# Contracting 128 rows in every pass of the k and v products, with zeros in the padded rows

### What does this kernel compute?

```python
q = (layernorm(x) @ q_w + q_b)           # contracts 256 features
kv = (ctx @ kv_w + kv_b)                 # contracts 192 features: 128 + 64
k, v = kv[..., :256], kv[..., 256:]      # per head of 16 features
x = x + (softmax(q @ k.T / 4) @ v) @ proj_w + proj_b
logits = layernorm(x) @ gate_w + gate_b  # top 3 of 64 experts per token
x = x + sum_over_top3(gate * (gelu(xf @ w1[e] + b1[e]) @ w2[e] + b2[e]))
```

### What was edited?

The second chunk of the k and v products is contracted over all 128 rows. Rows 64 to 127 of that chunk in wk, wv and both buffers of c_parts are filled with zeros once, at the start, by VectorE: it zeroes the unused rows of cT and copies them into both parts of the four tensors. Later writes to c_parts touch rows 0 to 63 of the chunk only, so the zeros stay. The memset and the copies stand ahead of the subtractions that make the second parts of the weights, and TensorE's first wait on the weights counts them too.

```diff
-        W_CONST = 12
+        W_CONST = 21
...
-                def product(o, left, right, rows2, first, second):
+                def product(o, left, right, first, second):
 
                     passes = [(c, a, b) for c in range(2) for a, b in PART_PAIRS]
                     for i, (c, a, b) in enumerate(passes):
-                        k = rows2 if c else P
-                        last = mm(o, left[0:k, a, c, first], right[0:k, b, c, second], start=(i == 0), stop=(i == len(passes) - 1))
+                        last = mm(o, left[:, a, c, first], right[:, b, c, second], start=(i == 0), stop=(i == len(passes) - 1))
                     return last
 
-                def project(w, src, rows2, done):
+                def project(w, src, done):
                     for half in range(2):
-                        last = product(wa_ps[:, half], w, src, rows2, slice(half * P, (half + 1) * P), slice(0, S))
+                        last = product(wa_ps[:, half], w, src, slice(half * P, (half + 1) * P), slice(0, S))
                     last.then_inc(done, 1)
...
-                        project(wq, x_parts, P, q_p)
+                        project(wq, x_parts, q_p)
...
-                        project(wk, c_parts[b0.parity], DC2, k_p)
+                        project(wk, c_parts[b0.parity], k_p)
...
-                            last = product(wa_ps[:, t], c_parts[b1_.parity], wv, DC2, slice(t * P, (t + 1) * P), slice(0, D))
+                            last = product(wa_ps[:, t], c_parts[b1_.parity], wv, slice(t * P, (t + 1) * P), slice(0, D))
...
+            v.memset(cT[DC2:P, 1, :], 0.0).then_inc(const_d, 1)
             for parts, src in chunks:
                 v.tensor_copy(parts[0], src).then_inc(const_d, 1)
-            dve.wait_ge(const_d, len(chunks))
+            dve.wait_ge(const_d, 1 + len(chunks))
+            for padded in (wk, wv, c_parts[0], c_parts[1]):
+                for a in range(2):
+                    v.tensor_copy(padded[DC2:P, a, 1, :], cT[DC2:P, 1, :]).then_inc(const_d, 1)
             for parts, src in chunks:
                 v.tensor_tensor(parts[1], src, parts[0], ALU.subtract).then_inc(const_d, 1)
```

### What did one profiled run look like?

How to read it: one execution, slowest core, us unless ns; L and a number is a source line. 1 busy time by engine, 2 the same in 40 slices (tenths; PEclk the granted TensorE clock), 3 DMA queues, 4 the chain that set the end, 5 groups by cost and what they waited for, 6 DMA issues and landing times. The chain is left out here.

```text
span 1575.5 us, 34977 instructions
## 1 busy us (share of the span) xinstructions
PE 1360.9 (86%) x10319; PEld 1084.7 (69%) x10319; DVE 770.0 (49%) x2394; ACT 671.8 (43%) x1636; POOL 702.1 (45%) x1171
## 2 busy tenths in 40 slices
PE   3688898899899788888988988869899899999997
PEld 2466666666666566666666666559788799888886
DVE  2456677677678677667766766621111111111111
ACT  3255555555555455545545555513222222222222
POOL 4234545545545544544544453334443444443433
PEclk9999899899889989989988998969999999999999
DMA  5334544544534544543454444649999999999993
GB/s 123 97 92 121 135 110 123 136 110 127 142 105 128 140 107 117 124 131 102 124 132 114 117 115 110 216 146 322 306 286 303 304 301 346 298 328 308 300 314 86
DMA packets 220189, 281.47 MB, mean 179 GB/s; under 512 B 15472, under 2 KB 189168, under 8 KB 220144
## 3 DMA queue, kind: packets, MB, share of 16 engines
q1 hardware_dynamic: 207856, 262.03, 55.7%
q0 software_dynamic: 12288, 18.88, 5.6%
HBM read 227.90 MB, written 52.43 MB: 178 GB/s over the span
## 5 line engine op out<-in xcount | busy, mean ns | idle before, releaser
L873 DVE TENSOR_REDUCE mx<-sm_ps 128x2 f32<-128x512 f32 x512 | 341.8, 684 | 218.5 <-PE sm_ps L464 217.6
L759 ACT ACTIVATE prob<-st_ps 128x512 f32<-128x512 f32 x512 | 293.0, 593 | 180.9 <-PE st_ps L474 178.8
L464 PE MATMUL sm_ps<-k_stack,q_stack 96*128 96x256 bf16 x1024 | 216.6, 297 | 128.3 <-DMA k_stack<-k_dram 126.9
L1232 POOL DMA_INDIRECT out<-prob,idx_out x64 | 102.9, 1608 | 257.5 <-DMA out<-prob,idx_out 168.6
L464 PEld LDWEIGHTS sm_ps<-k_stack,q_stack 96*128 96x128 bf16 x1024 | 87.5, 104 | 184.1 <-issue 126.0
L474 PE MATMUL st_ps<-q_stack,k_stack 98*128 98x256 bf16 x1024 | 211.1, 290 | 0.7 <-ACT prob L759 0.5
L487 PE MATMUL av_ps<-prob,v_ones 128*32 128x256 f32 x2048 | 161.5, 440 | 0.0
L831 ACT ACTIVATE prob<-sm_ps,b1c 128x128 f32<-128x128 f32 x256 | 73.2, 369 | 185.3 <-PE sm_ps L679 185.3
L831 ACT ACTIVATE prob<-st_ps,b1c 128x128 f32<-128x128 f32 x256 | 73.2, 369 | 179.0 <-PE st_ps L679 179.0
L679 PEld LDWEIGHTS sm_ps<-prob,w1r 128*128 128x128 f32 x1024 | 122.1, 196 | 2.5 <-DVE prob L1046 0.9
L679 PE MATMUL sm_ps<-prob,w1r 128*128 128x128 f32 x1024 | 122.4, 279 | 0.5 <-DVE prob L1046 0.5
(11 more groups left out here) (155 smaller groups left out, 2347.1 us busy)
## 6 DMA issues: line engine op xcount, KB each, us to landing
w1r<-in_L_ffn_w SPq DMA_DIRECT2D x64, 1024.0 KB, 7.6
w2r<-in_L_ffn_w SPq DMA_DIRECT2D x64, 1024.0 KB, 5.7
q_dram<-q_parts SPq DMA_DIRECT2D x32, 384.0 KB, 2.7
k_dram<-k_parts SPq DMA_DIRECT2D x32, 384.0 KB, 2.7
q_stack<-q_dram SPq DMA_DIRECT2D x64, 192.0 KB
k_stack<-k_dram SPq DMA_DIRECT2D x64, 192.0 KB
rows_dram<-rows SPq DMA_DIRECT2D x32, 320.0 KB, 2.3
xb<-in_x SPq DMA_DIRECT2D x32, 256.0 KB, 9.3
```

The lines of the kernel that those rows point to most:

```text
L464: last = mm(sm_ps[h % 2][:, t], q_stack[p][0:ROWS, h, t * P:(t + 1) * P], k_stack[p][0:ROWS, h, :], start=True, stop=True)
L759: nc.scalar.activation(prob[quad % 2][:, s % 4], st_ps[s % 2][:], ACT.Exp, scale=float(HD) ** -0.5).then_inc(prob_s, 1)
L873: v.tensor_reduce(mx[b1_.parity][:, :, s], sm_ps[s % 2][:], AX.X, ALU.max).then_inc(mx_s, 1)
L1232: g.indirect_dma_start(out_rows[:, :], bass.IndirectOffsetOnAxis(ap=idx_out[p][:], axis=0), y[p], None, compute_op=ALU.add).then_inc(y_out ...
```

### What were the times without the change?

| | |
|---|---|
| time, median of 3 | 1589.41 us |
| profiled execution, span | 1575.5 us |
| loop over batches, then experts | 0 to about 1010 us, 1010 to 1575.5 us |
| 100 to 930 us: PE, DVE, ACT, POOL busy | 730.3, 579.7, 440.5, 404.7 us |
| 1010 to 1575.5 us: PE busy, share of the DMA engines | 502.6 us, 0.89 |
| L505, matmuls of the products | 384 each for q, k and v; of those 64 for k and 64 for v are listed with 64 rows |

### What was expected?

The prediction took the per-batch k_stack wait, ended by a chain that VectorE's work holds, as the bound. Gain 3 us minus 2 us added at the start made it 1 us faster: 1588 us, range 1577 to 1594.

### Did it help?

The edit cost 0.67% of the run time.

| | before | changed |
|---|---|---|
| time, median | 1594.31 us (19 runs, 1584.83 to 1604.19) | 1602.74 us (19 runs, 1595.21 to 1614.44) |
| ratio, 95% interval | 1 | 1.0067 [1.0043, 1.0091] |
| profiled execution, span | 1575.5 us | 1608.3 us |
| routing table ready (`slot_tok`), that is the end of the loop over batches | 1040.4 us | 1056.5 us |
| from there to the end (the experts) | 535.1 us | 551.8 us |

The change makes the kernel 0.67% slower. The profiled execution of before was faster than any of its 19 timed ones (a span of 1575.5 us, with the lowest time at 1584.83 us) and that of the changed kernel one of its slower ones, so their difference of 32.8 us overstates the change; what is to be explained is the 8.4 us between the medians, 10.7 us by the ratio. 16.1 us of the 32.8 lie in the loop.

A forecast was written before the change was run, and what follows sets the result against it.

The forecast's parts named there:

- The step that failed: Loop over batches: v's gain only lengthens the k_stack wait, VectorE holds k's chain; almost all of 43 us becomes idle TensorE.
- The size of the saving: k and v products in the loop: row-count switches cost 0.68 us per product, 43 us of TensorE time over 32 batches.
- The zero rows: Padded passes of the k and v products: zero rows cost nothing, since 256 columns pace a pass.
- VectorE holds the chain that leads to the store: `left` for k in the loop: no idle VectorE time before it in 54 instances, so VectorE's other work holds the chain.
- the strongest rival named: VectorE's work moves forward with TensorE; k's gain counts in 28 batches, 19 us, giving 1570 us; faster by over 0.5%: 0.19.
- The start: Before the weight subtractions: a memset and eight copies on VectorE add some 2 us on the path.
- The first batches: First four batches and the last, where VectorE has less to do: about five times 0.68, some 3 us gained.

### Why the prediction missed: the freed TensorE time moved transfers, not the end

The kernel was predicted to stay within 0.5% (1588 us, a 1 us gain); it became 0.67% slower, with a median of 1602.74 us against 1594.31.

**Main cause, as measured.** TensorE is spared about 1.4 us per batch. It ends its batch 1.1 us sooner after the store of k (7.61 instead of 8.69 us) and thereby releases the loads of the stacks' second halves 1.0 us sooner (7.07 instead of 8.05 us after the k store, means over the batches). They run into the first halves still in flight, on which every next batch waits: 2.11 MB instead of 1.76 have moved when the first scores start, and these start 13.10 us after the store instead of 12.26 (12.50 in a second trace of the kernel before). From the first scores to the next store it takes 17.63 us instead of 17.94 and 17.98. So the period grows from 30.20 and 30.48 us to 30.73, on average by 0.4 us, or about 11 us over 28 batches; the two traces of the kernel before differ by 0.28 us themselves. With the second halves (and the loads behind them) held back to 8.75 us, and nothing else changed, the changed kernel took 0.9994 [0.9957, 1.0032] of the time of before; held back to 9.95 us, 0.9948 [0.9909, 0.9988]. Over the six traces in which the second halves do not wait for the first, a release at 7.07, 7.70, 8.05, 8.07, 8.75 and 9.95 us went with first scores at 13.10, 12.82, 12.26, 12.50, 11.98 and 11.92 us, and with 2.11 MB moved falling to 1.47. The floor of 1.46 MB is what is issued ahead of the second halves: the store of k, q_stack and k_stack with 384 KB each, and the output with 256 KB.

**The step that failed** is the expectation that almost all of the saved time, that of the v product above all, only turns into idle TensorE ahead of the wait and changes nothing else. It took the landing of the stacks as fixed once their own issue was fixed. The issue was indeed fixed: k_stack follows the store by 4.46 us in both (means). But the landing depends on what else is in flight, and TensorE, off the critical path, decides when that starts. The wait grew by 1.9 us per batch: 1.1 us because TensorE was done sooner, as predicted, and 0.8 us because the stacks landed later, which the prediction had at nothing. The rows for this were in the trace of before: the second half's q_stack was issued at 728.57 us, 4.8 us ahead of the first scores at 733.40 us, and the waits of the issuing queue name TensorE's exponential scores as the last releaser, 27 times for 30.0 us. The question left out was what a faster TensorE triggers.

**What held.** (1) The size of the saving: the v product took 1.51 us to the next load after the change, as q does (1.53), where a product with 64 rows in half of its passes had taken 2.21. The zero rows added nothing: in the k product of the kernel before, matmuls of 64 and of 128 rows took 322 ns each in the mean. The Trainium skill, "TensorE: Matmul & The Clock Gate", section "Why this matters for your kernels", says that a single matmul of 32 rows takes the same time as one of 128 rows; the trace agrees for 64 rows against 128, with these 322 ns. (2) VectorE holds the chain that leads to the store: ScalarE's first part of k came 12.77 us after the first scores instead of 13.59, but `left` only at 14.48 instead of 14.71, and all of that 0.23 us had been won earlier in the batch: the q product began 7.21 us after the first scores instead of 7.44. So the strongest rival named, that the k product's gain counts in full for 1570 us, was rightly held unlikely. That holds for the 0.7 us of one product: a TensorE that is faster from the first scores on does bring the store forward, as told below. (3) The start: a first transpose 1.9 us later, where some 2 us were expected.

**What was too small or missing.** The first batches gained less than the 3 us assumed. The first scores came 1.8 us late (44.68 us), the second batch's still 0.3 us late (73.42 against 73.12), and by the third it was 3.3 us (103.74 against 100.43) in these two traces: the collision is there from the beginning.

**The rival that fell.** That padding costs the 0.67% by itself, through its rows, the clock or the start (1.9 us of it), cannot be: with the second halves held back the same padded matmuls with the same start made the kernel as fast as before or faster. Nor did the clock suffer on the way: from the first transposes of xn to the q product the changed kernel took 6.38 us, before 6.67 (6.75 in the second trace), and from 130 to 940 us the granted clock was 0.89, in the two traces of the kernel before 0.90 and 0.89. In one batch's stretch from the store to the first scores the granted clock was 0.93 before and 0.91 after; that stretch ends with the longer wait, and TensorE's work in it was done sooner than before.

**How the transfers get into each other's way.** That loads issued later hold up earlier ones is measured (13.10 against 11.98 us for a release at 7.07 and at 8.75 us). The Trainium skill, "DMA: Bandwidth & Descriptors", section "Queues, rings and completion order", says that each DMA engine takes descriptors in ring order, but that a later one may finish its write before an earlier one. These traces agree in so far as order of issue gave no protection: 0.35 MB more had moved before the first halves were complete. Which of the later loads it is shows in the sizes of the packets: those of the stacks have 4096 bytes, those of x and of the output 1024, those of the context 768. By the first scores, 0.30 MB of the second halves had moved in the kernel before and almost nothing of the loads behind them; in the changed kernel it was 0.46 MB of them, 0.15 MB of x and 0.04 MB of the context (xb was issued 10.82 instead of 11.82 us after the store). With the second halves released at 8.75 us it was 0.13 MB of them and nothing else. So the second halves alone go with the difference between 12.26 and 11.98 us; how much of the step to 13.10 us is due to the loads behind them was not separated.

**What else gained.** With the second halves held until the first have landed, the kernel gained 3.0% without the padding and 3.7% with it. That is more than the sooner landing can give: without the padding the period fell by 1.3 to 1.6 us. In 17 of 27 batches there TensorE no longer waited over 1 us ahead of the first scores, its granted clock stayed at 1.00, and the next store of k followed the first scores after 15.57 us; in the 10 with such a wait the clock was 0.68 in the mean up to the q product, and it was 17.94 us. 2.4 us in 17 of 27 batches are 1.5 us per batch.

**What stays open.** How far the experts take part: in the profiled executions they took 535.0 to 538.2 us in three traces without the padding, and 535.3 to 551.8 us in five with it. The 16.7 us more of the profiled changed kernel are not explained.

### What carries over to other kernels?

When an engine off the critical path gets faster, list what its last instructions of a stage release, and look whether that falls on a transfer which the path waits for; here about 1.4 us of saved matmul time per batch cost 0.4 us. Such a gain needs the order of the transfers fixed along with it: the wait that holds back the loads not yet needed belongs on the landing of the urgent ones, or on an event near it, not on the moment when their buffers happen to come free. Equal row counts save TensorE time where products alternate between 64 and 128 rows; that this shortens a stage which waits for TensorE is likely, but no run here shows it.

### What did the runs show of the hardware?

Switching the row count between passes costs TensorE time. In the loop, at a granted clock of 1.00, twelve passes in groups of 128, 64, 128 and 64 rows took 2.21 us to the next load, all of 128 rows 1.51 to 1.53 us. Of the 0.68 us, 0.60 us lie within the twelve loads (2.08 against 1.48 us), which is 0.20 us for each of the three changes of row count. In the first batch, where a load took 330 ns instead of 188, the gap stands in the timeline of before as idle time of PEld between groups of three loads, 0.22 us each:

```profile
22.14 0.71 PEld L505 LDWEIGHTS wa_ps<-c_parts,wk 64*128 64x128 f32 x3 [0.22 <-issue]
23.08 0.71 PEld L505 LDWEIGHTS wa_ps<-c_parts,wk 128*128 128x128 f32 x3 [0.22 <-issue]
24.02 0.71 PEld L505 LDWEIGHTS wa_ps<-c_parts,wk 64*128 64x128 f32 x3 [0.22 <-issue]
```

Loads issued later on the same queue slowed earlier ones: each 0.1 MB more that moved ahead of the first scores went with about 0.2 us more until they could start (0.35 MB and 0.84 us between before and changed).

And a wait of TensorE costs more than its length. Behind a wait of 3.29 us for the stacks the granted clock was 0.50, TensorE's lower level of 1.2 GHz, over 4.92 us from the transposes of xn on. From the first transposes to the q product the same work took 4.73 us at a granted clock of 1.00, and 6.76 us where the wait ahead of it was over 1 us.
